# Input loads first, weight preparation moved behind the first barrier, semaphores cleared by ranges, and a new lane order

**Trace summary.** How to read it: one execution, slowest core, us unless ns; L and a number is a source line. 1 busy time by engine, 2 the same in 40 slices (tenths; PEclk the granted TensorE clock), 3 DMA queues, 4 the chain that set the end, 5 groups by cost and what they waited for, 6 DMA issues and landing times.

```text
span 1015.7 us, 13734 instructions
## 1 busy us (share of the span) xinstructions
PE 776.3 (76%) x4486; PEld 568.2 (56%) x4488; DVE 759.6 (75%) x1635; ACT 686.5 (68%) x2061; POOL 317.7 (31%) x191
## 2 busy tenths in 40 slices
PE   1895586777978898797878468777797889889782
PEld 0584346666556555565657334666655744657561
DVE  2667857777655679999997875778766576998994
ACT  1445389995589489758534538999558859767850
POOL 3142107776466200000025210688746620000000
PEclk9987698999999899989987778799999999779997
DMA  6500012221000000010000000223100000000000
GB/s 163 157 1 1 0 47 70 87 93 43 21 1 1 1 1 1 1 37 1 1 22 1 0 1 29 86 88 95 45 19 1 1 1 0 1 1 1 1 1 21
DMA packets 28961, 29.04 MB, mean 29 GB/s; under 512 B 7268, under 2 KB 19290, under 8 KB 28890
## 3 DMA queue, kind: packets, MB, share of 16 engines
q1 hardware_dynamic: 26776, 27.19, 9.2%
q10 hardware_dynamic: 2114, 0.99, 0.4%
HBM read 26.33 MB, written 1.84 MB: 28 GB/s over the span
## 4 chain that ended last, share of the span: by engine, by line
DVE 36%; PE 26%; ACT 20%; POOL 7%; issue 5%; DMA 2%; POOLq 0%; DVEq 0%; ACTq 0%
DVE mem L1844 13%; ACT mem L1368 8%; DVE mem L1827 6%; POOL mem L1926 6%; ACT mem L1310 4%; ACT mem L1291 3%; PE ps L961 2%; PE ps L1134 2%; PE ps L1000 2%; PE ps L1098 2%; DVE mem L1668 2%; DVE mem L1778 2%; PE ps L1087 2%; PE ps L1036 1%; PE ps L1147 1%
## 5 line engine op out<-in xcount | busy, mean ns | idle before, releaser
L1884 POOL TENSOR_TENSOR rs<-ve,minus_half 128x4 f32<-128x4 f32 (+1 forms) x56 | 88.4, 1580 | 492.4 <-DVE ve L1465 419.6
L1926 POOL TENSOR_TENSOR mem<-mem 128x1024 f32<-128x1024 f32 x64 | 150.9, 2378 | 105.7 <-DVE mem L1668 103.6
L1668 DVE TENSOR_TENSOR_SCAN mem<-mem,ps 128x1024 f32<-128x1024 f32 x64 | 143.3, 2275 | 52.3 <-PE ps L903 52.0
L1844 DVE SCALAR_TENSOR_TENSOR mem<-mem 128x1024 f32<-128x1024 f32 x128 | 160.4, 1283 | 17.1 <-ACT mem L1165 10.4
L1412 ACT ACTIVATE mem<-mem 128x32 f32<-128x32 f32 x768 | 166.8, 313 | 7.1 <-PE ps L1134 7.1
L1134 PE MATMUL ps<-ident,mem 128*128 128x128 f32 x1024 | 140.8, 290 | 37.2 <-DVE mem L1844 35.2
L1165 ACT ACTIVATE mem<-ps 128x1024 f32<-128x1024 f32 (+6 forms) x127 | 92.9, 747 | 105.3 <-PE ps L1087 46.7
L1134 PEld LDWEIGHTS ps<-ident,mem 128*128 128x128 f32 x1024 | 120.4, 149 | 74.8 <-DVE mem L1844 52.3
L1368 ACT ACTIVATE mem<-ps,mem,rs 128x77 f32<-128x77 f32 x256 | 101.9, 449 | 21.2 <-DVE mem L1721 21.1
L903 PE MATMUL ps<-ident,mem 128*128 128x128 f32 x512 | 77.9, 307 | 47.9 <-ACT mem L1310 21.1
L1310 ACT ACTIVATE mem<-mem 128x256 f32<-128x256 f32 x240 | 100.2, 494 | 0.0
(11 more groups left out here) (228 smaller groups left out, 1283.4 us busy)
## 6 DMA issues: line engine op xcount, KB each, us to landing
mem<-bc_rows SPq DMA_DIRECT2D x64, 256.0 KB, 3.3
mem<-in_x_dram SPq DMA_DIRECT2D x4, 256.0 KB, 5.4
mem<-in_L_ffn_w_q_dram SPq DMA_DIRECT2D x2, 512.0 KB, 7.7
mem<-key_rows SPq DMA_DIRECT2D x2, 512.0 KB
out_dram<-x SPq DMA_DIRECT2D x4, 256.0 KB, 2.3
mem<-in_mask_BxSxS_ik_dram SPq DMA_DIRECT2D x4, 154.0 KB, 3.8
a_k<-in_L_xattn_Wk_dram SPq DMA_DIRECT2D x1, 512.0 KB, 7.6
key_rows<-mem SPq DMA_DIRECT2D x1, 512.0 KB, 8.3
```

The lines of the kernel that those rows point to most:

```text
L1668: nc.vector.tensor_tensor_scan((HS, TU)[n % 2][s][:].rearrange(flat), dA[s][:, n % 2].rearrange(flat), dbu.rearrange(flat), 0.0, ALU.mult, ...
L1844: nc.vector.scalar_tensor_tensor(out=wh, in0=wh, scalar=TH[s][:, k % 2, h:h + 1], in1=wh, op0=ALU.is_ge, op1=ALU.mult).then_inc(G("wh_read ...
L1926: nc.gpsimd.tensor_tensor(HC[s][:, n % 2], (HS, TU)[n % 2][s][:], spread(CQ[s][:, n % 2, :], 1, DJ), ALU.mult)\
```

**Timings so far.**

- device time, median of 3 runs: 1018.46 us (1017.96 to 1019.2)
- the profiled execution: its own time: 1017.51 us
- its span in the trace: 1015.7 us
- mean granted TensorE clock: 0.904 of full speed
- busy: PE / DVE / ACT / POOL: 776.3 / 759.6 / 686.5 / 317.7 us
- chain that ended last, by engine: DVE 36%, PE 26%, ACT 20%, POOL 7%
- store of one output sequence, issue to landing: 2.3 us
- all DMA traffic: 29.04 MB, most of it in the first 50 us and once a pass

**Reference program.**

```python
def L0_attn(x, ...):
    u = depthwise_conv3(x @ w_in + b_in)             # 3 streams of 128
    h = silu(silu(t @ w1 + b1) @ w2 + b2) @ w3 * exp(-t * abs(filt_bias))
    v = streams[2] * streams[0]
    v = _fftconv(v, h, filt_bias)
    return (v * streams[0]) @ w_out + b_out

def L0_ffn(x, w1, b1, w2, b2):
    def weight_quant(w):
        scale = 1.0 / clip(mean(abs(w)), 1e-5, None)
        return clip(round(w * scale), -1, 1) / scale
    def bitlinear(x, w, b):                          # activations rounded to 8 bits too
        return einsum('bsi,oi->bso', activation_quant(rmsnorm(x)), weight_quant(w)) + b
    return bitlinear(gelu(bitlinear(x, w1, b1)), w2, b2)

def L1_xattn(x, ctx, Wq, Wk, Wv, Wo, bo, gq, gk):
    q, k = rmsnorm(x @ Wq) * gq, rmsnorm(ctx @ Wk) * gk
    return softmax(q @ k.T / sqrt(64)) @ (ctx @ Wv) @ Wo + bo

x = layernorm(x + L0_attn(x));  x = layernorm(x + masked_attention(x, ctx));  x = layernorm(x + L0_ffn(x))
x = layernorm(x + selective_scan(x));  x = layernorm(x + L1_xattn(x, ctx));  x = layernorm(x + experts(x))
```

**Change tried.** The first block's loads are reordered: the inputs of both lanes go out among the first, and the weights Wk, Wv, Wo and the two matrices to be rounded (`mid_loads`) are issued in the second block, after the barrier. The write and read-back of the filter and the write of `key_rows` move there too, all on the sync queue and ahead of the late loads. The rounding runs inside the lanes, one matrix in each, in steps of the first two sublayers. The semaphores are cleared by ranges of neighbouring numbers. `LANE_RUNS` is a new table for all five engines (only the first line of each shown).

```diff
         pen_at = 8 * S
+        PREP = pen_at + NB * C + 2 * NB * C + S + 4
         _, LG, LE, PT = per_lane(
...
         key_pick = KEY_PICK[0]
-        key_made = mem[1][:, 0:NE].rearrange("p (i j) -> p i j", i=NK)
-        prep = carve(mem[0], dict(q1_w=(P, (FK, P), F32), q2_w=(P, (F,), F32), q_t=(P, (F,), F32),
-                                  q1_n=(P, (FK, P), BF16), q2_n=(P, (F,), BF16), taps=(P, (2 * P,), F32)))
-        q1_w, q2_w, q_t, q1_n, q2_n, taps = prep.values()
+        key_made = mem[1][:, 9 * DJ * S:9 * DJ * S + NE].rearrange("p (i j) -> p i j", i=NK)
+        q_w, q_t, q_n = [
+            [carve(mem[s], dict(front=(P, (PREP,), F32), q_w=(P, (F,), F32), q_t=(P, (F,), F32),
+                                q_n=(P, (F,), BF16), taps=(P, (2 * P,), F32)))[name] for s in range(LANES)]
+            for name in ("q_w", "q_t", "q_n")]
+        taps = carve(mem[0], dict(front=(P, (PREP + 2 * F + F // 2,), F32), taps=(P, (2 * P,), F32)))["taps"]
         FRONT = (P, (9 * DJ * S,), F32)
...
         made = {}
-        WEIGHTS = dict(turned=6)
+        WEIGHTS = dict(turned=8, q_ready=3)
         lane_sems = [q for n in TURNS for q in sg[n]] + [dve_step, act_step]
...
             (m_alog[:], L1_attn_A_log.rearrange("(k p) n -> p k n", p=P)),
-            (a_gq[0:E, :], column(L1_xattn_gq)),
-            (a_gq[E:2 * E, :], column(L1_xattn_gq)),
-            (a_gk[0:E, :], column(L1_xattn_gk)),
-            (a_gk[E:2 * E, :], column(L1_xattn_gk)),
-        ]
-        quant_loads = [
-            (q1_w[:], L0_ffn_w1.rearrange("(k p) d -> p k d", p=P)),
-            (q2_w[:], L0_ffn_w2),
         ]
...
             (beta[:], down(L0_xattn_beta)),
-            (a_k[:], L1_xattn_Wk.rearrange("d h e -> d (h e)")),
+            (a_gq[0:E, :], column(L1_xattn_gq)),
+            (a_gq[E:2 * E, :], column(L1_xattn_gq)),
+            (a_gk[0:E, :], column(L1_xattn_gk)),
+            (a_gk[E:2 * E, :], column(L1_xattn_gk)),
+        ]
+        mid_loads = [
             *[(a_v[s][:], L1_xattn_Wv.rearrange("d h e -> d (h e)")[:, 4 * s * P:4 * (s + 1) * P])
...
               for s in range(LANES)],
+            (q_w[0][:].rearrange("p (k d) -> p k d", k=FK), L0_ffn_w1.rearrange("(k p) d -> p k d", p=P)),
+            (q_w[1][:], L0_ffn_w2),
+            (a_k[:], L1_xattn_Wk.rearrange("d h e -> d (h e)")),
         ]
...
         ]
-        ALL_FILTER, ALL_QUANT = 16 * len(filter_loads), 16 * len(quant_loads)
-        ALL_LOADED = 16 * len(loads)
+        ALL_FILTER, ALL_LOADED, ALL_MID = 16 * len(filter_loads), 16 * len(loads), 16 * len(mid_loads)
         ALL_LATE = 16 * len(late_loads) + 16 * len(expert_loads)
...
                         sp.dma_start(to, of).then_inc(p_filter, 16)
-                    sp.dma_start(*quant_loads[0]).then_inc(p_quant, 16)
+                    sp.dma_start(XI[0][:], x[0].rearrange("(k p) d -> p k d", p=P)).then_inc(sg["x_loaded"][0], 16)
                     for to, of in loads[0::2]:
                         sp.dma_start(to, of).then_inc(p_load, 16)
-                    sp.wait_ge(p_const, 2)
-                    sp.dma_start(key_rows.rearrange("p (i j) -> p i j", i=NK), key_made).then_inc(p_const, 16)
+                    sp.dma_start(XI[1][:], x[1].rearrange("(k p) d -> p k d", p=P)).then_inc(sg["x_loaded"][1], 16)
                     for s in range(LANES):
-                        inputs(sp, s, s)
-                sp.wait_ge(p_hrow, 1)
-                sp.dma_start(row(h_pad), f_row[:]).then_inc(p_toe, 16)
-                sp.wait_ge(p_toe, 16)
-                sp.dma_start(taps[:], bass.AP(h_pad.tensor, 0, [[1, P], [1, 2 * P]])).then_inc(p_toe, 16)
-                sp.wait_ge(p_const, 18)
+                        sp.dma_start(CT[s][:], ctx_1024[s]).then_inc(sg["ctx_loaded"][s], 16)
+                    for s in range(LANES):
+                        sp.dma_start(MK[s][:], mask_BxSxS2_ik1[s].rearrange("(k p) c -> p k c", p=P))\
+                            .then_inc(sg["mask_loaded"][s], 16)
...
-                pe.wait_ge(p_dve, 3)
-                pe.matmul(PS[0][:, 1, 0:2], ones[:], q_abs[:], start=True, stop=True).then_inc(p_pe, 1)
-                pe.wait_ge(p_dve, 4)
-                for k in range(FK):
-                    pe.transpose(PS[1][:, 2, :].bitcast(BF16)[:, k * P:(k + 1) * P], q1_n[:, k, :], ident_bf[:])
-                for k in range(FK):
-                    mm = pe.transpose(PS[1][:, 3, :].bitcast(BF16)[:, k * P:(k + 1) * P],
-                                      q2_n[:, k * P:(k + 1) * P], ident_bf[:])
-                mm.then_inc(p_pe, 1)
                 pe.wait_ge(p_load, ALL_LOADED)
...
                         act.dma_start(to, of).then_inc(p_filter, 16)
-                    act.dma_start(*quant_loads[1]).then_inc(p_quant, 16)
                     for to, of in loads[1::2]:
...
                 nc.scalar.activation(m_aexp[:], m_alog[:], ACT.Exp).then_inc(p_act, 1)
-                act.wait_ge(p_pe, 5)
-                nc.scalar.activation(q1T[:], PS[1][:, 2, :].bitcast(BF16)[:, 0:F], ACT.Copy)
-                nc.scalar.activation(q2T[:].rearrange("p a b -> p (a b)"),
-                                     PS[1][:, 3, :].bitcast(BF16)[:, 0:F], ACT.Copy).then_inc(p_act, 1)
                 act.wait_ge(p_load, ALL_LOADED)
...
                                         f_decay[:, ::-1], ALU.mult).then_inc(p_hrow, 1)
-                dve.wait_ge(p_quant, ALL_QUANT)
-                nc.vector.tensor_reduce(q_abs[:, 0:1], q1_w[:].rearrange("p a b -> p (a b)"), AX.X, ALU.add,
-                                        apply_absolute_value=True)
-                nc.vector.tensor_reduce(q_abs[:, 1:2], q2_w[:], AX.X, ALU.add,
-                                        apply_absolute_value=True).then_inc(p_dve, 1)
-                dve.wait_ge(p_pe, 4)
-                w.link(nc.vector.tensor_scalar(q_clip[:], PS[0][:, 1, 0:2], 1.0 / (F * D), 1e-5,
-                                               ALU.mult, ALU.max))
-                w.link(nc.vector.reciprocal(q_scale[:], q_clip[:]))
-                nc.vector.tensor_scalar(q_deq[:], q_clip[:], 1.0 / 127.0, None, ALU.mult)
-                for k, (of, to) in enumerate([(q1_w[:].rearrange("p a b -> p (a b)"),
-                                               q1_n[:].rearrange("p a b -> p (a b)")), (q2_w[:], q2_n[:])]):
-                    w.link(nc.vector.tensor_scalar(q_t[:], of, q_scale[:, k:k + 1], ROUND, ALU.mult, ALU.add))
-                    w.link(nc.vector.tensor_scalar(q_t[:], q_t[:], -ROUND, 1.0, ALU.add, ALU.min))
-                    last = nc.vector.tensor_scalar(to, q_t[:], -1.0, None, ALU.max)
-                    if k == 0:
-                        w.link(last)
-                last.then_inc(p_dve, 1)
+                dve.wait_ge(p_load, ALL_LOADED)
                 w.link(nc.vector.tensor_tensor(a_g[:], a_gq[:], a_gk[:], ALU.mult))
...
-                dve.wait_ge(p_load, ALL_LOADED)
-                dve.wait_ge(p_toe, 32)
-                nc.vector.tensor_copy(toe[:], taps[:, ::-1])
                 made["dve"] = w.steps
...
         LANE_RUNS = dict(
-            sync=("0 1 3 2 2 2 1 1 1 1 2 1 1 1 2 2 2 1 1 2 1 1 1 1 2 3 2 1 1 1 5 2 1 2 4 2 2 1 1 1 1 1 1 "
...
-            tensor=("3 3 2 1 1 1 3 2 1 1 1 1 1 1 1 1 1 1 1 1 3 1 1 1 1 2 1 1 1 4 5 5 5 5 1 1 1 1 1 1 1 1 1 "
...
-            scalar=("4 4 1 1 3 2 2 1 1 2 2 1 1 1 2 1 1 1 1 1 1 1 1 4 4 1 1 4 4 4 1 1 4 4 3 3 1 1 2 2 1 1 2 "
...
-            vector=("3 3 2 1 2 2 2 1 1 1 1 1 1 1 1 1 1 1 1 2 4 3 1 2 2 1 2 4 1 1 1 1 4 4 1 1 1 1 1 1 1 1 2 "
...
-            gpsimd=("1 1 3 3 2 1 2 3 1 1 1 1 1 1 1 1 2 1 1 1 2 2 2 1 1 2 1 1 1 1 2 1 1 2 1 2 2 2 1 1 3 2 2 "
...
+            sync=("1 1 2 2 2 2 1 1 2 1 1 1 2 1 3 1 1 1 1 1 1 2 1 2 1 3 2 1 1 1 5 2 1 2 2 2 1 2 1 1 1 1 3 "
...
+            tensor=("1 2 2 1 1 1 3 1 2 3 2 1 1 2 1 1 1 1 1 2 3 1 1 3 4 3 1 1 1 1 1 1 4 5 1 2 3 1 1 2 1 1 1 "
...
+            scalar=("1 1 1 1 2 2 1 1 2 2 2 1 1 1 1 2 2 1 2 3 4 3 1 1 1 1 1 2 2 1 1 1 1 2 1 2 3 2 1 1 4 4 3 "
...
+            vector=("3 2 1 1 3 1 2 4 2 2 2 2 1 1 1 1 1 1 1 1 1 1 1 1 4 4 1 1 1 2 3 2 1 1 1 1 4 4 1 1 1 1 1 "
...
+            gpsimd=("1 1 1 1 2 2 1 1 1 1 2 2 1 1 1 1 1 1 2 1 1 1 2 1 3 1 1 1 1 1 1 2 1 2 1 1 1 1 1 3 3 2 2 "
...
                     with nc.allow_non_contiguous_dma("small vectors down the partitions"):
+                        sp.wait_ge(p_hrow, 1)
+                        sp.dma_start(row(h_pad), f_row[:]).then_inc(p_toe, 16)
+                        for to, of in mid_loads:
+                            sp.dma_start(to, of).then_inc(p_mid, 16)
+                        sp.wait_ge(p_toe, 16)
+                        sp.dma_start(taps[:], bass.AP(h_pad.tensor, 0, [[1, P], [1, 2 * P]])).then_inc(p_toe, 16)
+                        sp.wait_ge(p_const, 2)
+                        sp.dma_start(key_rows.rearrange("p (i j) -> p i j", i=NK), key_made).then_inc(p_const, 16)
                         for to, of in late_loads:
```

(88 more changed lines are left out.)

**Estimate beforehand.** The prediction saw a serial filter path before the barrier and single semaphore clears at the end as the removable time. Its sum was 1018.5 - 12 (start) - 8 (tail) + 2.5 (rounding) = 1001 us, lane order zero, range 992 to 1008.

**Effect.** Change in run time: -0.31%.

The changed kernel took 1015.03 us (median of 7 runs) where the kernel before took 1018.12 us beside it: a ratio of 0.9969, with an interval of 0.9956 to 0.9982. It is faster, but by 3 us and not by the 17 us that were forecast. One of its seven runs took 1865.8 us, at a granted clock of 1.0, for a reason that is not known, and the ratio is taken from the other six, which lie between 1013.64 and 1016.56 us. The profiled execution took 1013.67 us, its span is 1011.8 us, and its mean granted TensorE clock 0.891 (0.904 before).

A forecast was written before the change was run, and what follows sets the result against it.

The forecast's parts named there:

- The two terms of the ends: At the program's start and end: 12 us saved before the first barrier and 8 us after the last computation.
- the fourth term: Over all lane stages: the new table reorders them all, counted as zero, with several microseconds either way.
- Start: Before the lanes: with the read-back and large weights moved behind it, the barrier falls at about 13 us, gaining 12 us.
- taps of the filter: After the barrier: read back behind 2.3 MB of weights, they arrive near the time of use, perhaps costing a microsecond or two.
- Tail: After the last computation: most of 13.3 us beyond the store should be 142 single clears; a few ranges save about 8 us.
- Rounding: Inside the lanes: about 5 us of added VectorE work, of which perhaps 2.5 us land on the path.
- New lane order: All lane stages: the new table's reordering counted as zero, with several microseconds either way.
- the strongest way to the other side: Lane work of 977 us: a table making one lane wait in every stage adds 2.5%, 24 us, giving 1025 us.
- The TensorE clock: Lanes: rival from the follow-ups; lower clock or shifted phase, not order, slows them, time within 2 us of 1015; no chance given.

**Why the prediction was wrong.**

The forecast was 1001 us, the sum of four terms: 12 us off the start, 8 us off the tail, 2.5 us added for the rounding, and nothing for the new lane order. The changed kernel took 1015.03 us. The two terms of the ends held, the rounding was measured by no run, and the fourth term is nearly the whole miss: the new lane order costs about 13 us, and it is the main cause of the measured outcome.

- **Start, -12 us forecast.** The barrier in front of the lanes would move from the end of the filter's round trip to about the end of the filter row. The first matmul of the lanes starts 12.8 us earlier, at 12.41 us instead of 25.17 us. Right. The taps of the filter, read back behind the large weights (seven loads of 2.1 MB together, where the forecast said 2.3), were expected near the time of use and perhaps a microsecond or two late; their copy on VectorE at 26.05 us waited for no DMA.
- **Tail, -8 us forecast.** The stretch from the last computation to the end fell from 13.3 to 3.9 us, and with the 142 single clears put back in the changed kernel it was 13.3 us again. Right in kind, and 1.4 us too small.
- **Rounding, +2.5 us forecast, from 5 us of VectorE work.** No run isolates it. The instructions took 4.5 us before the barrier and 7.1 us inside the lanes. The first three sublayers of the first pass grew by 7.9 us; the new order in the kernel before, without any rounding in the lanes, grew them by 6.1 us in the one execution that was traced; 1.8 us are left, less than the 2.7 us by which two traces differ in a stretch where steps and order are the same.
- **New lane order, "which I count as zero": the step that failed.** With the old order put back from the scan of the first pass on, and everything else of the change kept, the kernel took 1002.33 us instead of 1015.03 us, 12.7 us less. With the new order alone the kernel before took 1032.38 us instead of 1018.96 us, 13.4 us more. The traces put about 6 us of the loss in the first three sublayers of the first pass and 13.8 us in the second pass (11.8 by the mean of the two lanes).

The forecast allowed the table "several microseconds either way" and named it as the strongest way to the other side, with 24 us, but gave a slower kernel a chance of only 3%. The profile of the kernel before had a warning: the busiest engine was busy for 76% of the span (DVE 75%, ACT 68%), and the chain that ended last changed hands between DVE (36%), PE (26%), ACT (20%) and POOL (7%). So no single engine sets the time, and which lane's step stands first on an engine can. The table moved hundreds of steps: from the scan of the first pass on, 354 of VectorE's 615 places hold another step.

How an order costs time shows at the start of the second pass. The old one lets lane 0 start its next sublayer while lane 1 still has to be normalised, and the lanes come out of that sublayer about 7 us apart. The new one brings them in step there: lane 0 has its first result of the pass after 25.1 us instead of 18.5 us, and 4.8 us of that is a wait behind lane 1's matmuls on TensorE. Putting back the old order in the first three sublayers of the second pass alone returned 5.8 us. Putting it back on VectorE alone and in one sublayer returned 1.3 us by the ratios, which the intervals do not tell from nothing: lane 0 then still waited 2.76 us for TensorE. The Trainium skill, "PSUM — Partial Sum Buffer", section "Engine vs sequencer instructions", states that the queues of ScalarE, VectorE and GpSimd are strictly first in, first out, and that matmuls start and complete in program order; the trace agrees, as lane 0's product was ready at 526.5 us and its output matmul started at 531.35, behind lane 1's. How the new order costs its 6 us in the first pass, and the rest of the second, was not followed step by step.

The TensorE clock is a rival that moved along with the order. The granted clock of the second pass's first three sublayers was 0.67 of full speed in the changed kernel, 0.74 in the kernel before and in the three kernels that have the old order there on all engines, and 0.69 when the kernel before got the new order; over the span it was 0.891, 0.904 before, and 0.906 with the old order from the scan on. No run holds one fixed while it moves the other. But slower matmuls would show as more busy time of TensorE. In the second pass it was busy for 380.2 us in the changed kernel and for 377.9 us with the old order from the scan on, while the pass took 493.1 us against 479.5. So longer matmuls can account for about 2.3 of these 13.6 us; this is an estimate, since the ends of matmuls are modelled.

The parts do not add up fully: the new order on the kernel before costs 13.4 us of time, and the lanes of the changed kernel lose 18.2 us in the trace, of which 1.8 us can be the rounding.

**What to carry to other kernels.**

Where several engines are each busy for 68 to 76% of the time and the chain passes between them, treat the interleaving of independent work as a part of the schedule with a price of its own: here the change won 3.1 us (0.3%) with the new order and 16.6 us (1.6%) with the old one from the scan on. Change it in a run of its own, and try the old order wherever the steps allow it. When a new order loses, compare the two lanes' milestones stretch by stretch. A stretch in which nothing but the order differs points to the cause, and the old order put back there tests it. Put it back on all engines: on VectorE alone it returned next to nothing here.

Serial work at the very start and end was the safe gain here: what stood before the first barrier and behind the last result overlapped with nothing, and 22.1 us of it are gone from the trace, where 20 were forecast.

**What the runs showed of the hardware.**

First, clearing 142 semaphores one by one took 9.4 us more than clearing them by ranges, about 66 ns for each (9.4 / 142), on the path to the end.

Second, the same VectorE instruction could be three to four times longer beside a GpSimd instruction. The scaling of a weight matrix (128x512 with a scale per partition) took 0.48 and 0.49 us before the barrier, where GpSimd was idle. In the lanes of the changed kernel, VectorE:

```profile
42.87 1.33 DVE L1537 TENSOR_SCALAR mem<-mem,q_scale 128x512 f32<-128x512 f32 x1
44.23 0.43 DVE L1539 TENSOR_SCALAR mem<-mem 128x512 f32<-128x512 f32 x1
...
46.70 1.78 DVE L1537 TENSOR_SCALAR mem<-mem,q_scale 128x512 f32<-128x512 f32 x1
```

and GpSimd at that time:

```profile
42.64 1.27 POOL L1913 TENSOR_TENSOR r<-x,beta 128x512 f32<-128x512 f32 x1 [0.32 <-DVE x L1467]
43.88 3.09 POOL L1932 TENSOR_TENSOR rs<-ve,minus_half 77x16 f32<-77x16 f32 x1
46.94 1.27 POOL L1913 TENSOR_TENSOR r<-x,beta 128x512 f32<-128x512 f32 x1
```

Each long one ends about 0.3 us after a GpSimd addition of 1.27 us has ended (43.91 and 48.21 us). The convolution instruction L1492 shows the same: 0.75 us alone, 1.86 us at 514.84 us, where GpSimd ran the addition L1913. The small power on GpSimd (77x16), 3.09 us long, did not slow the instruction that ran in the middle of it (0.43 us). The Trainium skill, "SBUF — State Buffer", section "Who interferes with whom", states that VectorE contends with GpSimd for one shared pair of ports when it runs in a two-port mode, and with GpSimd's reads when it takes two inputs from SBUF; in a two-port mode whoever issues first has the pair for the whole instruction, and the other blocks fully. The trace agrees that the VectorE instruction waits for an addition to end. It does not agree on who goes first: the scaling at 46.70 us had started 0.24 us before the addition and was held up all the same. Nor does it agree for the power, which had started 0.35 us before the VectorE instruction of 0.43 us and did not hold it up.

The two long scalings are 2.1 of the 2.6 us by which the rounding took more of VectorE inside the lanes (7.1 us against 4.5 before the barrier). Such a hold-up may be a part of the lane order's loss too, because the order decides what falls beside what. The small product L1744 shows it in the changed kernel, VectorE and GpSimd:

```profile
302.69 1.22 POOL L1963 TENSOR_TENSOR mem<-mem 128x616 f32<-128x616 f32 x1
302.94 0.99 DVE L1744 SCALAR_TENSOR_TENSOR mem<-mem,rs 128x8 f32<-128x8 f32 x1
...
305.69 0.17 DVE L1744 SCALAR_TENSOR_TENSOR mem<-mem,rs 128x8 f32<-128x8 f32 x1
```

Ten of its 32 instances took over 0.25 us in the changed kernel, and five of 32 both in the kernel before and with the old order from the scan on; the mean was 397 ns against 257 with that old order, 4.5 us of VectorE time in all. No run shows how much of this lies on the path to the end.
